# Sums of the seven-product pairs in two groups, the last block of C in halves, the third tile in two transfers, one pair's low parts by accumulating DMA

### What does this kernel compute?

```python
wh = jnp.clip(white_features @ W_ft.T, 0.0, 1.0)   # 512x5120 @ 5120x256
bh = jnp.clip(black_features @ W_ft.T, 0.0, 1.0)   # 512x5120 @ 5120x256
x = jnp.concatenate([wh, bh], axis=1)
x = relu(x @ W1.T + b1)                            # 512 -> 32
x = relu(x @ W2.T + b2)                            # 32 -> 32
return (x @ W3.T + b3) * side_to_move[:, None]     # 32 -> 1
```

### Which lines change?

- The order of the pairs is another, still with seven marked "S". The ninth pair is marked "D": ScalarE writes `-high` of its features into `low`, and a transfer started by GpSimd adds the raw features to that from DRAM. VectorE makes the low parts of its weights alone.
- The sums are laid out in two groups (T1, T3, S3, S1 and T2, T4, S2, S4), each split and waited for by itself; the products that use the first group come third and fourth of the seven, and the two that use the tile's second row and the sums come last.
- The third tile comes in two transfers.
- The last of the four blocks is closed before the last pair; what the last pair adds to it goes into two fresh banks, 256 columns each, with layer-1 matmuls between them.

```diff
-PAIRS = "CCCCSCSCSCCSCSCSCSCC"
+PAIRS = "CCCCSCCSDSSCCCSSCSCC"
-ARRIVALS = [PIECES[0], [slice(0, H + BATCH), BLACK]]
-COMES_IN = [[0, 1, 2, 3], [0, 0, 1]]
+ARRIVALS = [PIECES[0]] + [[slice(0, H + BATCH), BLACK]] * 2
+COMES_IN = [[0, 1, 2, 3], [0, 0, 1], [0, 0, 1]]
-SUM_PARTS = (slice(0, 2 * BATCH), slice(2 * BATCH, SUMS))
-PART_MADE = (1, SUM_STEPS)
+SUM_PARTS = (slice(0, SUM_PART), slice(SUM_PART, SUMS))
+PART_MADE = (2, SUM_STEPS)
+HALVES = (slice(0, BATCH // 2), slice(BATCH // 2, BATCH))
...
# GpSimd
+            for t in range(RING, KT):
+                if transferred(t):
+                    gpsimd.wait_ge(negated, transfers_through(t))
+                    gpsimd.dma_start(low[:, t % RING, BOTH], packed_v[:, t, BOTH],
+                                     accum_op=ALU.add).then_inc(raw_added[t % RING], 16)
# ScalarE
+                    if transferred(t):
+                        nc.scalar.activation(low[:, s, BOTH], raw[:, s, BOTH], ACT.Copy,
+                                             scale=-1.0).then_inc(negated, 1)
+                    split_high(s, columns(t))
...
+            for p in range(RING // 2, KT // 2):
+                if PAIRS[p] != "D" or PAIRS[p - 1] != "S":
+                    split_pair(p)
+                if PAIRS[p] == "S":
+                    if PAIRS[p + 1] == "D":
+                        split_pair(p + 1)
+                    split_sums(SEVENS.index(p))
# VectorE
-                    dve.wait_ge(sums_high_ready, (k + 1) * len(SUM_PARTS))
-                    nc.vector.tensor_tensor(sums_low[:, b, :], sums[:, b, :], sums_high[:, b, :].bitcast(f32),
-                                            ALU.subtract).then_inc(sums_low_ready, 1)
+                    for i, cols in enumerate(SUM_PARTS):
+                        dve.wait_ge(sums_high_ready, k * len(SUM_PARTS) + i + 1)
+                        nc.vector.tensor_tensor(sums_low[:, b, cols], sums[:, b, cols],
+                                                sums_high[:, b, cols].bitcast(f32),
+                                                ALU.subtract).then_inc(sums_low_ready, 1)
+                elif PAIRS[p] == "D":
+                    dve.wait_ge(high_ready, split_through(v))
+                    nc.vector.tensor_tensor(low[:, su:su + 2, W_COLS], raw[:, su:su + 2, W_COLS],
+                                            high[:, su:su + 2, W_COLS].bitcast(f32),
+                                            ALU.subtract).then_inc(low_ready, 2)
...
+            dve.wait_ge(tile_used, 2 * LAST)
+            dve.wait_ge(shared_made, 3)
+            nc.vector.tensor_tensor(shared[:, 3, :], acc[3][:, :], shared[:, 3, :],
+                                    ALU.subtract).then_inc(shared_made, 1)
...
+            for g in range(GROUPS - 1):
+                finish(g, slice(0, BATCH), acc[g], g + 1)
+            for i, (cols, bank) in enumerate(last_halves):
+                finish(GROUPS - 1, cols, bank, GROUPS + i)
# TensorE
-                pe.wait_ge(sums_low_ready, k + 1)
-                block_product(c21, of_tile(v, W1), of_sums(T4))
-                block_product(c12, of_sums(S4), of_tile(v, BLACK)).then_inc(tile_used, 1)
-                block_product(p5, of_sums(S1), of_sums(T1), first, stop)
-                block_product(p6, of_sums(S2), of_sums(T2), first, stop)
-                last = block_product(p7, of_sums(S3), of_sums(T3), first, stop)
+                pe.wait_ge(sums_low_ready, k * len(SUM_PARTS) + 1)
+                block_product(p5, of_sums(S1), of_sums(T1), first, stop)
+                block_product(p7, of_sums(S3), of_sums(T3), first, stop)
+                pe.wait_ge(sums_low_ready, k * len(SUM_PARTS) + 2)
+                last = block_product(p6, of_sums(S2), of_sums(T2), first, stop)
+                block_product(c21, of_tile(v, LOWER), of_sums(T4))
+                block_product(c12, of_sums(S4), of_tile(v, BLACK)).then_inc(tile_used, 1)
...
-            for g in range(GROUPS):
-                grouped(g).then_inc(group_done, 1)
-            pe.wait_ge(shared_made, 4)
             for g in range(GROUPS - 1):
-                layer1(g)
+                grouped(g, acc[g]).then_inc(group_done, 1)
+            pe.wait_ge(shared_made, GROUPS + 1)
+            layer1(0)
+            for i, (cols, bank) in enumerate(last_halves):
+                grouped(GROUPS - 1, bank, cols, first=True).then_inc(group_done, 1)
+                layer1(i + 1)
             layer1(GROUPS - 1).then_inc(l1_done, 1)
```

More of the change, by code:

```diff
@@ L49 @@
 WHOLE = slice(0, ROW)
-NO_BLACK = slice(0, H + BATCH)
+UPPER = W1
+LOWER = W0
+SINGLES = slice(P, H + BATCH)
 FINE = 4
@@ L54 @@
     + [[W_COLS, WHITE, BLACK]] * (FINE - 1) + [[WHOLE]] * (RING - FINE)
-ARRIVALS = [PIECES[0], [slice(0, H + BATCH), BLACK]]
-COMES_IN = [[0, 1, 2, 3], [0, 0, 1]]
+ARRIVALS = [PIECES[0]] + [[slice(0, H + BATCH), BLACK]] * 2
+COMES_IN = [[0, 1, 2, 3], [0, 0, 1], [0, 0, 1]]
 PARAMS_AFTER = 2 * RING
 EXTRA = sum(len(p) for p in PIECES) - RING
[L63 to L68, removed]
+T1, T3 = (slice(i * BATCH, (i + 1) * BATCH) for i in range(2))
+S3, S1 = (slice(2 * BATCH + i * P, 2 * BATCH + (i + 1) * P) for i in range(2))
+SUM_PART = 2 * BATCH + 2 * P
+T2, T4 = (slice(SUM_PART + i * BATCH, SUM_PART + (i + 1) * BATCH) for i in range(2))
+S2, S4 = (slice(SUM_PART + 2 * BATCH + i * P, SUM_PART + 2 * BATCH + (i + 1) * P) for i in range(2))
+SUMS = 2 * SUM_PART
+SUM_PARTS = (slice(0, SUM_PART), slice(SUM_PART, SUMS))
 SUM_STEPS = 6
-SUM_PARTS = (slice(0, 2 * BATCH), slice(2 * BATCH, SUMS))
-PART_MADE = (1, SUM_STEPS)
+PART_MADE = (2, SUM_STEPS)
+HALVES = (slice(0, BATCH // 2), slice(BATCH // 2, BATCH))
 def split_through(t):
@@ L82, in columns, with transferred, transfers_through @@
 def columns(t):
-    return NO_BLACK if PAIRS[t // 2] == "S" and t % 2 == 0 else WHOLE
+    return SINGLES if PAIRS[t // 2] == "S" and t % 2 == 0 else WHOLE
+def transferred(t):
+    return PAIRS[t // 2] == "D"
+def transfers_through(t):
+    return sum(transferred(i) for i in range(t + 1))
 def feature_net_kernel(
@@ L103, in feature_net_kernel @@
     ACT = mybir.ActivationFunctionType
-    assert KT % RING == 0 and RING % 2 == 0 and SEVENS[0] >= RING // 2 and SEVENS[-1] < LAST
+    assert KT % RING == 0 and RING % 2 == 0 and SEVENS[0] >= RING // 2 and SEVENS[-1] < LAST - 1
     packed_v = packed.rearrange("(p t) n -> p t n", t=KT)
@@ L118, in sem @@
             return ctx.enter_context(nc.semaphore(name))
-        raw_padded = sb("raw", [P, RING * ROW + H])
-        raw = raw_padded[:, 0:RING * ROW].rearrange("p (s n) -> p s n", s=RING)
+        raw_flat = sb("raw", [P, RING * ROW])
+        raw = raw_flat[:, :].rearrange("p (s n) -> p s n", s=RING)
         high = sb("high", [P, RING, ROW], f32r)
@@ L152, in feature_net_kernel @@
         l1_ps, l2_ps, l3_ps = p1, p5, p6
+        last_halves = ((HALVES[0], p7), (HALVES[1], p6))
         piece_loaded = [[sem(f"piece_loaded{t}_{i}") for i in range(len(a))] for t, a in enumerate(ARRIVALS)]
@@ L158, in feature_net_kernel @@
         tile_used = sem("tile_used")
+        negated = sem("negated")
+        raw_added = [sem(f"raw_added{s}") for s in range(RING)]
         sum_made = sem("sum_made")
@@ L161, in feature_net_kernel @@
         sums_low_ready = sem("sums_low_ready")
-        sums_used = sem("sums_used")
         sevens_done = sem("sevens_done")
@@ L184, in loaded, with added_through @@
             return (turn if s < len(ARRIVALS) else turn + 1) * 16
+        def added_through(t):
+            return 16 * sum(transferred(i) for i in range(t % RING, t + 1, RING))
         def quarter(q):
@@ L201, in _ @@
                 sync.wait_ge(low_ready, split_through(t - RING))
+                if transferred(t - RING):
+                    sync.wait_ge(negated, transfers_through(t - RING))
                 sync.dma_start(raw[:, t % RING, :], packed_v[:, t, :]).then_inc(raw_loaded[t % RING], 16)
@@ L236, in _, with split_pair, split_sums @@
                     split_high(s, cols)
[L237 to L253, removed]
+            def split_pair(p):
+                for t in (2 * p, 2 * p + 1):
+                    s = t % RING
+                    act.wait_ge(raw_loaded[s], loaded(t))
+                    act.wait_ge(tile_used, t - RING + 1)
+                    if transferred(t):
+                        nc.scalar.activation(low[:, s, BOTH], raw[:, s, BOTH], ACT.Copy,
+                                             scale=-1.0).then_inc(negated, 1)
+                    split_high(s, columns(t))
+            def split_sums(k):
+                b = k % SUM_BUFS
+                if k >= SUM_BUFS:
+                    act.wait_ge(tile_used, 2 * SEVENS[k - SUM_BUFS] + 2)
+                for cols, made in zip(SUM_PARTS, PART_MADE):
+                    act.wait_ge(sum_made, k * SUM_STEPS + made)
+                    nc.scalar.activation(sums_high[:, b, cols], sums[:, b, cols],
+                                         ACT.Copy).then_inc(sums_high_ready, 1)
```

(67 more changed lines are left out.)

### What did one profiled run look like?

The page is one execution under the profiler, slowest core; times in us unless marked ns, Lnnn a source line. Parts: engine busy times, 40 slices in busy tenths (PEclk is TensorE's granted clock), DMA queues, the critical chain, the costliest instruction groups (busy, mean ns, idle before and its releaser), DMA issues.

```text
span 118.2 us, 1354 instructions
## 1 busy us (share of the span) xinstructions
PE 112.5 (95%) x512; PEld 89.2 (75%) x512; DVE 102.7 (87%) x107; ACT 65.5 (55%) x65; POOL 8.9 (8%) x23
## 2 busy tenths in 40 slices
PE   5988999999899899989999999999999999999983
PEld 2575888887688688868888888888888888888740
DVE  0481989899999999999999999999999999972861
ACT  4553977779438905995279339906962794200000
POOL 1000000000000000089900000000000000000000
PEclk9999999999999999999999999999999999999998
DMA  3999999999969829984999569829970000000000
GB/s 90 285 344 371 421 424 419 414 411 414 374 170 329 315 102 270 310 285 96 372 307 411 206 172 327 307 92 307 300 265 10 0 0 0 0 0 0 6 0 1
DMA packets 6862, 26.39 MB, mean 223 GB/s; under 512 B 1200, under 2 KB 1592, under 8 KB 6856
## 3 DMA queue, kind: packets, MB, share of 16 engines
q1 hardware_dynamic: 6344, 26.22, 61.7%
q0 software_dynamic: 512, 0.09, 0.4%
HBM read 26.30 MB, written 0.00 MB: 222 GB/s over the span
## 4 chain that ended last, share of the span: by engine, by line
PE 53%; DVE 26%; DMA 14%; issue 2%; SPq 1%; ACT 1%; DVEq 0%
PE acc L366 32%; DMA raw<-packed 14%; DVE low L258 7%; DVE sums_low L316 5%; DVE low L320 5%; DVE sums L269 4%; PE p L409 4%; PE p L407 4%; PE p L408 4%; DVE sums L275 3%; PE acc L407 3%; PE acc L409 3%; PE acc L408 3%; SPq L196 1%; DVE sums L282 1%
## 5 line engine op out<-in xcount | busy, mean ns | idle before, releaser
L231 ACT ACTIVATE high<-raw 128x1280 fp32r<-128x1280 f32 (+3 forms) x49 | 46.4, 1004 | 7.5 <-DMA raw<-packed 6.9
L258 DVE TENSOR_TENSOR low<-raw,high 128x1280 fp32r<-128x1280 f32 (+3 forms) x31 | 29.5, 982 | 7.3 <-ACT high L231 6.7
L366 PE MATMUL acc<-high 128*128 128x512 f32 (+1 forms) x106 | 33.7, 393 | 1.0 <-ACT high L231 1.0
L366 PE MATMUL acc<-high,low 128*128 128x512 f32 (+1 forms) x106 | 33.0, 386 | 0.0
L249 ACT ACTIVATE sums_high<-sums 128x1024 fp32r<-128x1024 f32 (+1 forms) x14 | 17.9, 1277 | 25.6 <-DVE sums L275 19.7
L366 PE MATMUL acc<-low,high 128*128 128x512 f32 (+1 forms) x106 | 32.1, 385 | 0.0
L320 DVE TENSOR_TENSOR low<-raw,high 128x2560 fp32r<-128x2560 f32 x9 | 25.2, 2822 | 0.0
L366 PEld LDWEIGHTS acc<-high 128*128 128x128 f32 x106 | 19.9, 190 | 6.1 <-ACT high L231 2.3
L366 PEld LDWEIGHTS acc<-high,low 128*128 128x128 f32 x106 | 19.9, 190 | 4.0
L366 PEld LDWEIGHTS acc<-low,high 128*128 128x128 f32 x106 | 19.6, 188 | 4.0
L316 DVE TENSOR_TENSOR sums_low<-sums,sums_high 128x2560 fp32r<-128x2560 f32 x7 | 19.8, 2822 | 0.0
(11 more groups left out here) (60 smaller groups left out, 77.3 us busy)
## 6 DMA issues: line engine op xcount, KB each, us to landing
raw<-packed SPq DMA_DIRECT2D x38, 640.0 KB, 5.7
raw<-packed SPq DMA_DIRECT2D x2, 256.0 KB, 3.8
raw<-packed SPq DMA_DIRECT2D x3, 128.0 KB, 2.2
raw<-packed SPq DMA_DIRECT2D x1, 384.0 KB, 3.9
w_sb<-w1t POOLq DMA_DIRECT2D x1, 64.0 KB, 2.9
w_diag<-w2t POOLq DMA_DIRECT2D x4, 4.0 KB, 4.3
w_diag<-w3t POOLq DMA_DIRECT2D x4, 0.1 KB, 4.6
b_col<-b POOLq DMA_DIRECT2D x4, 0.1 KB, 4.9
```

Of the source, the lines that this page charges most:

```text
L231: nc.scalar.activation(high[:, s, cols], raw[:, s, cols], ACT.Copy).then_inc(high_ready, 1)
L258: nc.vector.tensor_tensor(low[:, s, cols], raw[:, s, cols], high[:, s, cols].bitcast(f32), ALU.subtract).then_inc(low_ready, 1)
L366: return nc.tensor.matmul(acc[side * HB + hb][:, cols], w[:, s, hb * P:(hb + 1) * P], x[:, s, start + cols.start:start + cols.stop], start ...
```

### How fast was the old version?

| | before |
|---|---|
| time, median of 3 | 119.57 us (119.34 to 120.04) |
| profiled execution, its own time | 120.04 us |
| its span | 118.2 us |
| PE (TensorE matmuls) busy | 112.5 us, 95% |
| DVE (VectorE) busy | 102.7 us, 87% |
| ACT (ScalarE) busy | 65.5 us, 55% |
| POOL (GpSimd) busy | 8.9 us, 8% |
| DMA | 26.39 MB, mean 223 GB/s |
| granted TensorE clock, mean | 0.996 |

### What did the forecast say?

The prediction took TensorE to bound the kernel, so only its idle time could be won: 119.57 - 0.7 (middle) - 0.5 (start) - 0.1 (end) = 118.3 us, 8 times in 10 between 117.5 and 119.5.

### Faster or slower?

New time over old: 0.9856, so faster.

| | before | after |
|---|---|---|
| time, median of 4 | 119.75 us (119.34 to 120.04) | 118.28 us (117.51 to 119.77) |
| ratio to before, 95% interval | | 0.9856 [0.9818, 0.9893] |
| profiled execution, its own time | 120.04 us | 118.48 us |
| its span | 118.2 us | 116.7 us |

The kernel is faster by 1.4%, and the whole interval lies beyond half a per cent. The slowest of the four runs after, 119.77 us, ran in a slower state of the chip and is left out of the ratio. From the page of the kernel after: the busy times of the engines, then the groups of VectorE and of GpSimd that changed (busy, mean ns of one, idle before), then the accumulating transfers (KB each, median us to landing).

The account below looks back on a forecast made before the run.

Parts of the forecast that it names:

- Only idle time of TensorE can be won: Whole kernel: TensorE is busy for 112.5 of 118.2 us and the change leaves its columns as they are.
- TensorE's three waits for the low parts of the sums: Middle: TensorE waits three times, 1.0 us in all, while VectorE has no gap; 0.7 us counted as won.
- VectorE in time nearly everywhere, most tightly at the eleventh pair: Middle: VectorE's low parts reach TensorE in time nearly everywhere, most tightly where two seven-product pairs now follow each other.
- The start: Third tile: its single transfer costs 0.59 us; weights and white features alone land about 0.6 us earlier; 0.5 us won.
- The end: Last blocks: little is won, as the blocks ahead of the halves end when they did; 0.1 us counted.
- would follow just as closely after the change: End: VectorE, done clipping the third block at 112.43, takes the two halves to 114.12, as closely after the change.
- The accumulating transfers come in time: Ninth pair: the transfers should start near 35 us and are needed near 48 us.
- twice the 5.7 us of a plain tile: Ninth pair: even an accumulating transfer taking twice a plain tile's 5.7 us fits before it is needed.
- The feared way to the other side: Ninth pair: transfers take over 13 us or hold up loads; TensorE stalls some 2.5 us, 120.8 us; slower overall 0.13.

### Why the total was right and its terms were not

The main cause of the gain: between the fifth and the eighteenth pair VectorE no longer holds TensorE up, which shortened that stretch from 74.89 to 72.91 us, by 1.98 us. Three parts of the change bear on it. With the ninth pair's low parts back on VectorE, the kernel took 119.66 us, 0.9993 [0.9969, 1.0017] of before, and the stretch 74.63 us; with the old order and no accumulating pair, 118.99 us and 74.03 us, so that what was left of the change gave 0.86 us of it; with both groups of sums waited for at once, 118.51 us and 73.58 us. The changed kernel run again, and with a change at its end alone, gave 72.95 and 73.09 us. VectorE takes 10.77 us for a seven-product pair with a plain one behind it and TensorE 10.20, so that while the two alternate, TensorE catches up with it at each turn. In the new order two plain pairs in a row, and one pair whose low parts come by DMA, give VectorE its lead back before two seven-product pairs follow each other.

- **Only idle time of TensorE can be won.** Right: its matmuls were busy for 112.5 us before and after.
- **TensorE's three waits for the low parts of the sums, counted at 0.7 us of a listed 1.0.** The mechanism was right; the size was off. The three waits are gone, but each had cost about 0.6 us and not 0.3: matmuls in a row start 0.23 us apart, and around the first wait the starts lay 0.76 and 0.34 us apart. The three came to 1.8 us. Reading the listed idle time as the price was the error. One new delay of 0.3 us came in, at the sixth pair's plain low parts (TensorE's start at 32.73).
- **VectorE in time nearly everywhere, most tightly at the eleventh pair.** Right in part. Without the accumulating transfers TensorE does stall at the eleventh pair (0.43 us listed, at 60.66) and at the twelfth (0.40, at 64.80). With them the tightest place is another: the changed kernel's one delay in this stretch is at the sixth pair.
- **The start, counted at 0.5 us for the third tile.** Not shown. The wait fell from 0.59 to 0.16 us, and TensorE was 0.68 us earlier at the third tile (11.01 against 11.69) and 0.41 us earlier at the fifth pair. But VectorE starts the fifth pair when the tenth tile lands, at 21.83 us in both traces, and TensorE then waited for VectorE, for 0.3 us at the sixth pair. With the third tile in one transfer again TensorE was 0.48 us later at the fifth pair and 0.13 us later at the eighteenth, both counted from VectorE's start; with two transfers and only the end of the kernel changed it was 0.53 and 0.18 us later, so neither number tells of the transfer. The medians were 118.28 us against 117.91 us for the changed kernel on the same chip, with intervals that overlap; how much of this difference is the transfer's stays open.
- **The end, counted at 0.1 us won.** Wrong in sign: it lost 0.44 us, from 8.16 to 8.60 us between the first addition and the output's transfer. The step that failed is that the halves "would follow just as closely after the change". It took VectorE's chain of additions and clips for what sets the end, and priced the two layer-1 groups ahead of the last half on TensorE, which it named, at nothing. But TensorE set the pace already before: its last matmul of the last block ended at 112.53 and VectorE's addition began at 112.56. The second half began 1.26 us after the first (109.47 to 110.73), where with nothing between them it begins 0.71 us after it (108.81 to 109.52, with the groups moved behind both); the layer-1 group took the other 0.55, and VectorE waited 0.44 us for the last half. With the groups moved behind both halves the stretch was 7.93 us and the kernel took 117.31 us, 0.9790 [0.9754, 0.9827] of before.
- **The accumulating transfers come in time.** Right. They were issued at 34.66 and 36.47 us and landed 8.9 and 11.3 us later, just within "twice the 5.7 us of a plain tile" that was allowed, thus by 47.8 us at the latest; TensorE started on the pair at 48.50 us without a wait. The feared way to the other side came in part: the plain tiles took a median of 8.4 us to land in place of 5.7, but TensorE did not stall for them.

Thus 118.3 us was met partly by luck, as the errors of the terms cancel: the stretch from the fifth to the eighteenth pair gave 1.98 us and not 0.7, that ahead of it nothing in the traces and not 0.5, and the end took 0.44 us where 0.1 was to be won.

### What carries over to other kernels?

A stall of a pipelined engine costs more than its listed idle time; take it from the distance between starts, as 0.64 us here against 0.38. Measure a change from the point where another engine or a transfer sets the pace anew, since what is won ahead of that point can be lost there. Before putting small work between two halves of a result that another engine waits for, price it on the engine that makes the halves: moved behind them, the layer-1 groups cost 0.67 us less at the end (7.93 against 8.60).

### What did the runs show of the hardware?

- An accumulating transfer of 512 KB from DRAM, issued by GpSimd, took 0.88 to 1.06 us of GpSimd and landed 8.9 to 11.3 us after; a plain 640 KB tile had a median of 5.7 us before and 8.4 us in the kernel after, queueing included. In the new order with the ninth pair done plainly it was 5.7 us again, so the rise comes with those two transfers. The Trainium skill, "DMA: Bandwidth & Descriptors", section "SWDGE vs HWDGE vs iDMA", says that accumulating during a transfer is for GpSimd's software-driven path alone; the trace agrees so far as its software queue's bytes grew from 0.09 to 1.14 MB.
- The tenth tile landed, by VectorE's start on the fifth pair, between 20.82 and 22.03 us in the profiled executions, the last being the changed kernel's second one (21.83 in its first). What moves it by 1.2 us is not known from these runs, and it hides effects of some tenths of a microsecond in the times.
